# Last pass of a four-layer graph network: maxima subtracted by VectorE, resets loaded to all partitions, two banks for half of the sums

### What does this kernel compute?

```python
def _edge_softmax(e, dst, n_nodes):
    seg_max = jax.ops.segment_max(e, dst, num_segments=n_nodes)
    ex = jnp.exp(e - seg_max[dst])
    seg_sum = jax.ops.segment_sum(ex, dst, num_segments=n_nodes)
    return ex / seg_sum[dst]
...
a = f_src[src] + f_dst[dst]
e = jnp.where(a >= 0, a, NEG_SLOPE * a)
sa = _edge_softmax(e, dst, n)
m = f_v[src] * sa
rst = jax.ops.segment_sum(m, dst, num_segments=n)
```

### What does the change do?

The eight matmuls of a group with which TensorE subtracted the maxima (a product with minus the identity, added to the turned logits in PSUM) are gone. In their place VectorE subtracts the maxima from the logits in SBUF, in a new stage `below` between the third and the fourth add, and TensorE only turns the result. The resets are no longer loaded to one partition and spread by a matmul: the DMA writes the row to all 128 partitions, and both scans read it there, as bf16 in SBUF. The PSUM bank that this frees becomes a second place for the sums of the first two items of a group, which now alternate between banks 0 and 6 from group to group.

```diff
--- before.py
+++ after.py
@@ -857,9 +857,9 @@
 
         def __init__(self, ctx, table, width, sums, slots=ROUND, fixed=(), sels=SPAN, own=0, turns=2, cleared=False,
                      source=src, half=SPAN, groups=N_GROUPS, reuse=ROUND, sel=None,
-                     rows=None):
+                     rows=None, first_banks=()):
             self.ctx, self.sb, self.sem, self.table, self.sums = ctx, ctx.sb, ctx.sem, table, sums
-            self.slots, self.sels, self.width = slots, sels, width
+            self.slots, self.sels, self.width, self.first_banks = slots, sels, width, first_banks
             self.source, self.half, self.groups, self.reuse = source, half, groups, reuse
             self.per_round = 2 * half
             self.rounds = (2 * ROUND // self.per_round, groups // self.per_round)
@@ -975,6 +975,8 @@
 
         def place(self, g, i):
 
+            if self.first_banks:
+                return (self.first_banks[g.r2], 1)[i // self.per_bank], i % self.per_bank * self.sums
             if self.per_bank == 1:
                 return i, 0
             return GROUP // self.per_bank * g.at(self.turns) + i // self.per_bank, i % self.per_bank * self.sums
@@ -983,8 +985,9 @@
 
             for i in items:
                 n_bank, col = self.place(g, i)
-                if i % self.per_bank == 0 and g.old(self.turns):
-                    PE.wait_ge(self.s_added[i + self.per_bank - 1], g.upto(-self.turns))
+                turns = 2 if self.first_banks and i < self.per_bank else self.turns
+                if i % self.per_bank == 0 and g.old(turns):
+                    PE.wait_ge(self.s_added[i + self.per_bank - 1], g.upto(-turns))
                 for at, rows in parts(i):
                     m = PE.matmul(bank[n_bank][:, col + at:col + at + rows.shape[1]], self.place_of_sel(g)[:, i, :],
                                   rows, start=True, stop=True)
@@ -1496,11 +1499,11 @@
 
 
         with Phase(nc, "e3", earlier) as ctx:
-            ps = EdgePass(ctx, fsv_t, 2 * D, W3, sels=2, turns=1, cleared=True)
+            ps = EdgePass(ctx, fsv_t, 2 * D, W3, sels=2, turns=1, cleared=True, first_banks=(0, 6))
             EDGES = GROUP * P
             far = ps.sb("far", [P, 2, GROUP, P])
             logit = ps.sb("logit", [P, SPAN, EDGES])
-            resets = ps.sb("resets", [1, 2, EDGES], BF16)
+            resets = ps.sb("resets", [P, 2, EDGES], BF16)
             ones_row = ps.sb("ones_row", [1, P], BF16)
             top = ps.sb("top", [P, SPAN, EDGES])
             sel_t = ps.sb("sel_t", [P, SPAN, GROUP, P])
@@ -1509,31 +1512,29 @@
             firsts, others = ps.sb("firsts", [P, N_GROUPS]), ps.sb("others", [P, N_GROUPS])
             first_row = top[0:1, 0, 0:N_GROUPS]
             first_b = ps.sb("first_b", [1, N_GROUPS], BF16)
-            minus = ps.sb("minus", [P, P])
             s_resets, s_far = ([ps.sem(f"{n}{u}") for u in range(2)] for n in ("resets", "far"))
             s_t = [ps.sem(f"t{u}") for u in range(SPAN)]
-            s_a, s_taken, s_l, s_r, s_run, s_top, s_d, s_exp, s_msg = (
-                ps.sem(n) for n in ("a", "taken", "l", "r", "run", "top", "d", "exp", "msg"))
+            s_a, s_taken, s_l, s_run, s_top, s_below, s_d, s_exp, s_msg = (
+                ps.sem(n) for n in ("a", "taken", "l", "run", "top", "below", "d", "exp", "msg"))
             s_rise, s_shrink, s_gap, s_first, s_f, s_scaled, start, s_heads, spread_heads = (
                 ps.sem(n) for n in ("rise", "shrink", "gap", "first", "f", "scaled", "start", "heads", "spread_heads"))
-            B_A, B_D, B_R, B_F = (2, 3), (4, 5), 6, 7
+            B_A, B_D, B_F = (2, 3), (4, 5), 7
             distance, at_zero = ps.selector()
             V.memset(top[:, SPAN - 1, :], LOW).then_inc(start, 1)
             V.memset(ones_row[:], 1.0).then_inc(start, 1)
-            V.tensor_scalar(minus[:], ident[:], -1.0, None, ALU.mult).then_inc(start, 1)
             for e in (V, A, PE):
-                e.wait_ge(start, 3)
+                e.wait_ge(start, 2)
             with nc.allow_non_contiguous_dma(reason="one number of each group, once"):
                 SP.dma_start(first_row, near_d[0:N_GROUPS, 1:2].rearrange("g a -> a g")).then_inc(s_heads, 16)
             V.wait_ge(s_heads, 16)
             V.tensor_copy(first_b[:], first_row).then_inc(start, 1)
-            PE.wait_ge(start, 4)
+            PE.wait_ge(start, 3)
             PE.matmul(bank[B_F][:, 0:N_GROUPS], ones_row[:], first_b[:], start=True, stop=True).then_inc(spread_heads, 1)
             V.wait_ge(spread_heads, 1)
             V.tensor_scalar(firsts[:], bank[B_F][:, 0:N_GROUPS], 1.0 / STEP, None, ALU.mult).then_inc(start, 1)
             V.tensor_scalar(others[:], bank[B_F][:, 0:N_GROUPS], node_step[:], None, ALU.not_equal).then_inc(start, 1)
             for e in (V, A, PE):
-                e.wait_ge(start, 6)
+                e.wait_ge(start, 5)
 
             def gather(g):
                 if g.old(SPAN):
@@ -1553,8 +1554,9 @@
 
             def load_resets(g):
                 if g.old(2):
-                    SP.wait_ge(s_r, g.upto(-2))
-                SP.dma_start(resets[:, g.r2, :], reset_d[ds(g.n, 1), :]).then_inc(s_resets[g.r2], 16)
+                    SP.wait_ge(s_top, g.upto(-2))
+                SP.dma_start(resets[:, g.r2, :], reset_d[ds(g.n, 1), :].to_broadcast([P, EDGES])
+                             ).then_inc(s_resets[g.r2], 16)
 
             def both_ends(g):
                 ps.have_rows(PE, g)
@@ -1581,32 +1583,31 @@
                 V.scalar_tensor_tensor(out=logit[:, g.at(SPAN), :], in0=bank[B_A[g.r2]], scalar=0.2,
                                        in1=logit[:, g.at(SPAN), :], op0=ALU.mult, op1=ALU.max).then_inc(s_l, 1)
 
-            def spread_resets(g):
-                PE.wait_ge(s_resets[g.r2], (g.turn(2) + 1) * 16)
-                if g.old(1):
-                    PE.wait_ge(s_top, g.upto(-1))
-                PE.matmul(bank[B_R], ones_row[:], resets[:, g.r2, :], start=True, stop=True).then_inc(s_r, 1)
-
             def top_before(g):
                 return top[:, (g.u - 1) % SPAN, EDGES - 1:EDGES]
 
             def forward(g):
                 V.wait_ge(s_l, g.upto(0))
-                V.wait_ge(s_r, g.upto(0))
+                V.wait_ge(s_resets[g.r2], (g.turn(2) + 1) * 16)
                 if g.old(1):
                     V.wait_ge(s_top, g.upto(-1))
                 if g.old(SPAN):
                     V.wait_ge(s_d, g.upto(-SPAN))
                     V.wait_ge(s_rise, g.upto(1 - SPAN))
-                V.tensor_tensor_scan(top[:, g.at(SPAN), :], bank[B_R], logit[:, g.at(SPAN), :],
+                V.tensor_tensor_scan(top[:, g.at(SPAN), :], resets[:, g.r2, :], logit[:, g.at(SPAN), :],
                                      top_before(g), ALU.add, ALU.max).then_inc(s_run, 1)
 
             def backward(g):
 
                 V.wait_ge(s_run, g.upto(0))
                 back = top[:, g.at(SPAN), EDGES - 2::-1]
-                V.tensor_tensor_scan(back, bank[B_R][:, EDGES - 1:0:-1], back, top[:, g.at(SPAN), EDGES - 1:EDGES],
+                V.tensor_tensor_scan(back, resets[:, g.r2, EDGES - 1:0:-1], back, top[:, g.at(SPAN), EDGES - 1:EDGES],
                                      ALU.add, ALU.max).then_inc(s_top, 1)
+
+            def below(g):
+                V.wait_ge(s_top, g.upto(0))
+                V.tensor_tensor(logit[:, g.at(SPAN), :], logit[:, g.at(SPAN), :], top[:, g.at(SPAN), :], ALU.subtract
+                                ).then_inc(s_below, 1)
 
             def shrinks(g):
 
@@ -1649,15 +1650,11 @@
                                        ).then_inc(s_scaled, 1)
 
             def below_top(g):
-                PE.wait_ge(s_top, g.upto(0))
+                PE.wait_ge(s_below, g.upto(0))
                 if g.old(2):
                     PE.wait_ge(s_msg, g.upto(-2))
                 for i in range(GROUP):
-                    PE.matmul(bank[B_D[g.r2]][:, i * P:(i + 1) * P], logit[:, g.at(SPAN), i * P:(i + 1) * P], ident[:],
-                              start=(i == 0), stop=False, is_transpose=True)
-                for i in range(GROUP):
-                    m = PE.matmul(bank[B_D[g.r2]][:, i * P:(i + 1) * P], top[:, g.at(SPAN), i * P:(i + 1) * P], minus[:],
-                                  start=False, stop=(i == GROUP - 1))
+                    m = PE.transpose(bank[B_D[g.r2]][:, i * P:(i + 1) * P], logit[:, g.at(SPAN), i * P:(i + 1) * P], ident[:])
                 m.then_inc(s_d, 1)
 
             def exps(g):
@@ -1680,10 +1677,10 @@
                 ps.scatter(g, lambda i: [(0, ps.row(g)[:, i, :])], (2, 3))
 
             ps.run([(0, gather), (0, load_far), (1, load_resets),
-                    (4, below_top), (1, both_ends), (5, factors), (5, sums_a), (2, spread_resets), (5, sums_b),
+                    (4, below_top), (1, both_ends), (5, factors), (5, sums_a), (5, sums_b),
                     (5, distance), (2, take), (4, shrinks), (5, at_zero), (4, at_firsts), (4, exps),
```

(2 more changed lines are left out.)

### Where does the old version spend its time?

The page is one execution under the profiler, slowest core; times in us unless marked ns, Lnnn a source line. Parts: engine busy times, 40 slices in busy tenths (PEclk is TensorE's granted clock), DMA queues, the critical chain, the costliest instruction groups (busy, mean ns, idle before and its releaser), DMA issues.

```text
span 4947.9 us, 94342 instructions
## 1 busy us (share of the span) xinstructions
PE 3566.4 (72%) x19831; PEld 2901.8 (59%) x19832; DVE 3490.5 (71%) x8355; ACT 2973.0 (60%) x7768; POOL 3358.5 (68%) x3539
## 2 busy tenths in 40 slices
PE   5444545553376666667688888888889999999994
PEld 3444444443365555555566666666667777777773
DVE  5555555556554444444777777777669999999998
ACT  2676767776532222221576666666558878878877
POOL 3777777776667777775277777777347766666663
PEclk8888888887687878788889999999989999999997
DMA  6666666664433333332022222222157666666662
GB/s 176 207 211 210 209 208 209 209 211 142 110 87 84 76 83 77 82 78 62 24 68 56 56 56 56 56 56 56 26 152 203 193 191 190 189 190 191 189 190 74
DMA packets 504343, 642.52 MB, mean 130 GB/s; under 512 B 113950, under 2 KB 336459, under 8 KB 504110
## 3 DMA queue, kind: packets, MB, share of 16 engines
q0 software_dynamic: 138064, 341.31, 26.2%
q1 hardware_dynamic: 365310, 299.65, 20.3%
q10 hardware_dynamic: 864, 0.39, 0.0%
HBM read 495.71 MB, written 85.91 MB: 118 GB/s over the span
## 4 chain that ended last, share of the span: by engine, by line
POOL 35%; issue 27%; DVE 16%; DMA 7%; PE 6%; DVEq 4%; ACT 3%; SPq 1%; POOLq 1%; ACTq 0%
POOL e_rows L925 25%; POOL acc L925 10%; DVE acc L1013 8%; DMA acc<-up_t,e_index 2%; DVE acc L1647 2%; DVEq L1018 2%; PE banks L989 2%; PE banks L1100 1%; PE banks L504 1%; DMA e_near<-near_d 1%; DMA e_rows<-kv_t,e_index 1%; PE banks L553 1%; DVEq L1013 1%; DMA sel_d<-e_sel_t 1%; DMA acc<-in_float_rows 1%
## 5 line engine op out<-in xcount | busy, mean ns | idle before, releaser
L1013 DVE TENSOR_TENSOR acc<-acc,banks 128x256 f32 (+1 forms) x3520 | 1350.0, 384 | 1009.6 <-PE banks L989 849.1
L925 POOL DMA_INDIRECT e_rows<-fsv_t,e_index x820 | 775.0, 945 | 344.4 <-issue 213.2
L925 POOL DMA_INDIRECT e_rows<-kv_t,e_index x820 | 775.3, 945 | 249.8 <-issue 240.7
L925 POOL DMA_INDIRECT e_rows<-x_t,e_index x792 | 749.6, 946 | 262.9 <-issue 239.9
L925 POOL DMA_INDIRECT acc<-up_t,e_index x800 | 757.2, 947 | 243.8 <-issue 222.8
L1100 PE MATMUL banks<-acc,e_sel_t 128*128 x1760 | 312.0, 332 | 559.9 <-ACT e_sel_t L1086 559.6
L1242 ACT ACTIVATE e_rows<-banks,e_rows 128x128 f32<-128x128 f32 x832 | 236.3, 369 | 731.1 <-DMA e_rows<-x_t,e_index 593.8
L1100 PEld LDWEIGHTS banks<-acc,e_sel_t 128*128 128x128 f32 x1760 | 269.4, 234 | 598.0 <-issue 597.3
L964 ACT ACTIVATE e_away<-node_iota,local 128x128 f32<-128x128 f32 x1760 | 555.0, 387 | 0.7 <-issue 0.7
L989 PE MATMUL banks<-e_rows,e_sel 128*128 128x256 f32 x1760 | 477.3, 394 | 91.2 <-DVE acc L1013 89.0
L989 PE MATMUL banks<-e_rows,acc 128*128 x1760 | 517.2, 446 | 15.8 <-issue 9.6
(11 more groups left out here) (229 smaller groups left out, 7604.3 us busy)
## 6 DMA issues: line engine op xcount, KB each, us to landing
e_near<-near_d SPq DMA_DIRECT2D x220, 258.0 KB, 4.6
sel_d<-e_sel_t SPq DMA_DIRECT2D x220, 256.0 KB
e_sel_t<-sel_d SPq DMA_DIRECT2D x220, 256.0 KB
e_far<-acc SPq DMA_DIRECT2D x880, 64.0 KB
acc<-in_attr_rows SPq DMA_DIRECT2D x207, 128.0 KB
e_rows<-kv_t,e_index POOLq DMA_INDIRECT x820
e_rows<-fsv_t,e_index POOLq DMA_INDIRECT x820
acc<-up_t,e_index POOLq DMA_INDIRECT x800
```

Source lines behind the costliest of these rows:

```text
L925: G.indirect_dma_start(out=self.rows[:, u, i, 0:self.width], out_offset=None, in_=self.table, in_offset=bass.IndirectOffsetOnAxis(ap=index ...
L1013: V.tensor_tensor(to, to, bank[n_bank][:, col:col + self.sums].unsqueeze(1), ALU.add).then_inc(self.s_added[i], 1)
```

### How long did it take before?

| | |
|---|---|
| time before, median of 3 runs | 4949.52 us (4948.02 to 4950.59) |
| profiled execution | 4949.59 us, span 4947.9 us |
| TensorE matmuls busy, whole span | 3566.4 us (72%) |
| VectorE busy, whole span | 3490.5 us (71%) |
| ScalarE busy, whole span | 2973.0 us (60%) |
| GpSimd busy, whole span | 3358.5 us (68%) |
| last pass, scans L1601 and L1608 | 220 each, mean 1276 and 1274 ns |
| last pass, eight negated passes of a group (L1659) | 1.06 us a group |
| last pass, spreading of the resets (L1588) | 0.38 us a group |

### What happened to the run time?

Run time went up by 1.5%.

The changed kernel takes 5025.73 us (median; 5017.76 to 5028.31), the kernel before 4950.31 us in the same comparison. The ratio is 1.0148, with a 95% interval from 1.0137 to 1.016: it is slower by about 75 us. The profiled execution took 5020.6 us, its span is 5018.9 us.

The account below looks back on a forecast made before the run. The prediction took VectorE to bound the last pass: 0.60 us for the subtraction less 0.21 us of hidden waiting gives 0.39 us a group, 86 us over 220 groups, less a few, hence 5032 us, range 5005 to 5068.

Parts of the forecast that it names:

- VectorE sets the step: Last pass over 220 edge groups: VectorE, busy 290.44 of 300 us, bounds the kernel; its timeline repeats every 5.49 us.
- TensorE's relief and the second place for sums are worth nothing: Last pass: TensorE loses 1.06 and 0.38 us of work a group and may run further ahead; no gain, off VectorE's path.
- The subtraction costs 0.60 us: VectorE, each group of the last pass: one added 128x512 subtraction, taken at 0.60 us, with no visible discount for SBUF operands.
- A part comes back: Last two adds of a group on VectorE: the subtraction between them hides 0.21 us of waiting.
- The wide reset load lands in time: Last pass: the wider reset load starts two groups before its scan and should land in time.
- The scans keep their pace: VectorE's scans: 1.27 us on 512 elements, set by the recurrence and not by where the resets lie.
- the rival: Two scans each 0.25 us shorter with bf16 resets from SBUF; step 0.11 us shorter, about 4925 us; chance of faster 0.05.
- a shorter start of the scans: VectorE's scans in the last pass: a slightly shorter start takes a few us off the 86 us.
- The sum: VectorE's step in the last pass: 0.60 - 0.21 = 0.39 us a group, 220 x 0.39 = 86 us, less a few.

### Why was the prediction right, and where its terms were a little off?

The main cause: in the last pass VectorE had no time to spare, and the change gave it one more operation per group. Added alone to the kernel before, the subtraction took it from 4950.5 to 5022.75 us, which is all but 3 us of the loss of the changed kernel (5025.73 us); taken out of the changed kernel alone, it brought the time back to 4954.02 us.

- **VectorE sets the step.** The prediction read this from 290.44 busy us in 300 and a timeline almost without holes. It held: VectorE is busy for 299.95 of 300 us after the change, and the mean step, 5.54 us before, is 5.87 us with the subtraction alone and with the whole change.
- **TensorE's relief and the second place for sums are worth nothing.** It held. TensorE's matmuls fell from 276.81 to 221.24 us in 300, and its waits for VectorE's adds grew from 44.2 to 156.0 us between 4000 and 4600 us. With the relief, the second place and the wide resets but without the subtraction the kernel took 4954.02 us against 4950.5 us.
- **The subtraction costs 0.60 us.** It was sized by start-to-start distances: a product of the same size, with one operand in PSUM, held the engine for 0.59 us. Measured, 0.60 to 0.61 us. The duration in the records, 0.68 us, would have made it too dear by 0.08 us a group, 18 us in all.
- **A part comes back, because the subtraction fills a wait between two adds.** Before, the fourth add stood right behind the third and had to wait for its result: the pair held the engine for 0.87 us, where a lone add holds it for 0.33 us. The prediction put the gain at 0.21 us; the pair now takes 0.31 + 0.33 = 0.64 us, a gain of 0.23 us. The run with the subtraction one place later shows that this is real: same instructions, the pair together again at 0.88 us, and 5073.56 us instead of 5025.73 us. The accumulator is a chain of five operations in each group (the rescaling and four adds), each waiting for the one before. Before, four other operations of VectorE stood between them and one joint stayed bare; the subtraction is the fifth. How much of the 0.23 us is the wait for the result itself is not shown: a register instruction of VectorE's queue, 0.06 us long, also runs between the two adds, and the subtraction hides both.
- **The wide reset load lands in time.** It held in the steady part, where VectorE waited for no DMA. With the wide resets alone the kernel took 4956.72 us, a ratio of 1.0009 (1.0 to 1.0019); there one scan near the start of the pass waited 3.1 us for its resets.
- **The scans keep their pace.** It held: 1276 ns with the resets in PSUM, 1279 ns with them in SBUF. So the rival, in which each scan gets 0.25 us shorter and the kernel comes out at about 4925 us, falls. The prediction also took off "a few" us for a shorter start of the scans. That step missed: there was no such gain. On the pace itself the Trainium skill, "DVE: opcode table, instruction layouts, handler registers and perf-mode slots", section "Datapath and trigger behaviour", says that the built-in scan feeds its result back through an earlier stage and therefore runs at half throughput. The trace agrees: 1.20 us from start to start on 512 elements against 0.60 us for the other operations of that size.
- **The sum.** Forecast 0.39 us a group and 86 us less a few, hence 5032 us; measured 5025.73 us. In the steady step the growth is 5.86 - 5.49 = 0.37 us, which over 220 groups is 81 us. The mean step grew by less, from 5.54 to 5.87 us, 73 us over the pass. The term that was missing is a hole that came back every ten groups, as often as the program's loop of ten steps turns. The starts of two scans on either side of it, first in the kernel before and then in the changed one:

```profile
4197.60 1.28 DVE L1601 TENSOR_TENSOR_SCAN e_top<-banks,e_top,e_logit 128x512 f32<-128x512 f32 x1
4203.57 1.28 DVE L1601 TENSOR_TENSOR_SCAN e_top<-banks,e_top,e_logit 128x512 f32<-128x512 f32 x1
```

```profile
4169.76 1.29 DVE L1597 TENSOR_TENSOR_SCAN e_top<-e_resets,e_top,e_logit 128x512 f32<-128x512 bf16 x1
4175.74 1.28 DVE L1597 TENSOR_TENSOR_SCAN e_top<-e_resets,e_top,e_logit 128x512 f32<-128x512 bf16 x1
```

Before, that step takes 5.97 us instead of 5.49 us, 0.48 us more; after the change it takes 5.98 us instead of 5.86 us, 0.12 us more. So 0.36 us in ten groups, about 8 us in the pass, came back. With the subtraction one place later no such hole is seen between 4000 and 4180 us (all steps 6.09 or 6.10 us). Why the hole shrinks was not tried and stays open.

### What carries over to other kernels?

When two engines are both above nine tenths busy, find the one whose timeline has no holes before moving work between them; here the work went to that one. A look at 300 us of the pass (VectorE busy 290.44 us, TensorE 276.81 us and waiting for VectorE) decided it. Size an added operation by the distance between starts, not by its duration, and look where it is put in the engine's order: between two adds of which the second waits for the first it lengthened the step by 0.37 us, one place further on by 0.60 us.

### What did the runs show of the hardware?

**A gather of GpSimd that starts while VectorE reads two inputs from SBUF is held up.** In the kernel before, where one input of each scan lies in PSUM, all 434 gather instructions between 4000 and 4600 us take 0.94 to 0.95 us. In the changed kernel the timeline of GpSimd reads:

```profile
4304.19 0.95 POOL L925 DMA_INDIRECT e_rows<-fsv_t,e_index  x1 [0.30 <-issue]
4305.44 1.55 POOL L925 DMA_INDIRECT e_rows<-fsv_t,e_index  x1 [0.30 <-issue]
4307.30 1.20 POOL L925 DMA_INDIRECT e_rows<-fsv_t,e_index  x1 [0.30 <-issue]
4308.80 0.94 POOL L925 DMA_INDIRECT e_rows<-fsv_t,e_index  x1 [0.30 <-issue]
4310.05 0.95 POOL L925 DMA_INDIRECT e_rows<-fsv_t,e_index  x1 [0.30 <-issue]
```

The two long ones, 1.55 and 1.20 us, start inside a scan: VectorE's scans start at 4304.96 and 4306.47 and hold it until 4306.16 and 4307.66. Both gathers end 0.83 to 0.84 us after the scan in which they started. The gather from 4304.19 has begun when the first scan starts and takes 0.95 us. Between 4000 and 4600 us of the changed kernel all 205 gathers that start inside a scan end 0.82 to 0.86 us after it, and the other 204 take 0.94 to 0.95 us. The subtraction does the same to a gather that starts inside it, which in the changed kernel none does; with the subtraction one place later, VectorE is in it from 4207.57 to 4208.17, and this gather ends 0.91 us after:

```profile
4207.84 1.24 POOL L925 DMA_INDIRECT e_rows<-fsv_t,e_index  x1 [0.30 <-issue]
```

The Trainium skill, "SBUF — State Buffer", section "Who interferes with whom", says that a VectorE instruction with two SBUF inputs contends with a GpSimd instruction that reads SBUF, and that one with at most one SBUF input, outside the two-port modes, does not. The traces agree for gathers that start during such an instruction, and not for those already under way: the mean gather took 0.95 us with one scan input in PSUM, 0.96 us with only the subtraction reading two tiles in SBUF, and 1.08 us with only the scans doing so.

The four gathers with their gaps of 0.30 us fill the step of 5.86 us (4304.19 to 4310.05) and never wait for a free place, where before GpSimd waited 78.9 us in 600 for one. Still, the full step did not pay for it, since with the subtraction alone, where the gathers are fast, it is just as long. Nor is it a floor for the step. The held gathers are released by the end of VectorE's own operation, and so their length follows VectorE: their mean is 1.08 us at a mean step of 5.54 us (with the wide resets alone), 1.17 us at 5.87 us (the changed kernel) and 1.22 us at 6.09 us (with the subtraction one place later). How short VectorE's step could get before the gathers hold it up was not tried.

**TensorE's granted clock fell, and not by the amount of its idle time.** Between 4300 and 4600 us it was 1.00 in the kernel before, which is the 2.4 GHz level all through, and 0.92 in the changed one, so part of the stretch ran at the lower level of 1.2 GHz. In most steps of the changed kernel TensorE stands still for 1.99 us before the second half of its sums. But without the subtraction the clock was 0.99, though the matmuls were busy for less time, 213.09 us against 221.24 us, and with the subtraction alone it was 0.95 at 239.86 us. What brings the clock down here stays open. It cost nothing, because TensorE was waiting for VectorE anyway: VectorE was busy for 299.95 of the 300 us.
